# Output projection, norms and routing of layer one of a two-layer model as one chunk pipeline; the experts scatter their results to the tokens; adding and the next norm by batch

## The edit

`stage_out0`, the token-major `stage_norm` and `stage_route0` become one stage, `stage_mix0`, in which PE, VectorE and ScalarE work on three chunks at a time, and in which the positions of a batch are counted by PE with running sums in PSUM. The denominators are inverted once for all chunks, in 128 partitions. The scatter of a batch is issued once that batch is placed. The tables `ROWS` and `OUT` are filled from DRAM at the start of the scores stage, where GpSimd also adds the norm's shift to x. Each row carries its token's number as a 129th element. The experts are written out without a loop; their first four weights are loaded in `stage_mix0`; the second product has the weights as its stationary operand and is transposed back; GpSimd scatters each expert's results to the tokens. `stage_merge0` reads them in order and works batch by batch through adding, norm and transposition.

```diff
+            sp.dma_start(g.ROWS[0:E0 * CAP], g.src["k_rows0"]).then_inc(tables_in, 16)
+            sp.dma_start(g.OUT[0:T], g.src["k_out0"]).then_inc(tables_in, 16)
...
             sp.wait_ge(stored[1], 16 + 64 * (NBH // 2 + 1))
...
+            for b in range(B):
+                xb = g.x[:, TB * b:TB * (b + 1), :]
+                nc.gpsimd.tensor_tensor(xb, xb, g.bc[:, 1, b:b + 1, :].to_broadcast([P, TB, D]), ALU.add).then_inc(x_shifted, 1)
...
+def stage_mix0(nc, g):
...
         block = ctx.enter_context(nc.Block())
+        picks = [None]
 
         @block.sync
         def _(sp):
-            for dst, src in ((wo[:], g.src["wo0"]), (bo[:], g.src["bo0"]), (sel[:], g.src["k_sel"])):
-                sp.dma_start(dst, src).then_inc(w_in, 16)
+            heads = g.NUM[1:1 + NBH].rearrange("n (h a) r q -> (n h) a r q", a=2)
+            sp.dma_start(den[:], heads[:, :, HD0, :]).then_inc(den_in, 16)
             for c in range(NC):
                 b, qh = c // 2, c % 2
                 rows = g.NUM[1 + H0 * b:1 + H0 * (b + 1)]
                 if c >= 2:
 
-                    sp.wait_ge(tot1, c - 1)
...
+                sp.dma_start(g.w2[:, e, :, :], g.src["w2"][e]).then_inc(w_in, 16)
...
-            for c in range(NC):
-                pe.wait_ge(den3, c + 1)
+            def share(c):
+                pe.wait_ge(den_inv, 1)
                 if c >= 2:
                     pe.wait_ge(aT_done, c - 1)
-                nc.tensor.matmul(psb[:, c % 2, :], sel[:], rden[:, 2, :], start=True, stop=True).then_inc(bcast, 1)
+                nc.tensor.matmul(psb[:, c % 2, :], sel[:, c, :], rden[:, 2, :], start=True, stop=True).then_inc(bcast, 1)
+            def project(c):
                 pe.wait_ge(aT_done, c + 1)
                 if c >= 2:
-                    pe.wait_ge(o_copied, c - 1)
+                    pe.wait_ge(onorm, c - 1)
+                nc.tensor.matmul(pso[:, c % 2].rearrange("p t d -> p (t d)"), g.ones[0:1, :], bo[:].rearrange("p t d -> p (t d)"),
+                                 start=True, stop=False, skip_group_check=True)
                 for k in range(4):
-                    nc.tensor.matmul(pso[:, c % 2, k, :], aT[:, c % 2, P * k:P * (k + 1)], wo[:], start=True, stop=False)
-                    last = nc.tensor.matmul(pso[:, c % 2, k, :], g.ones[0:1, :], bo[:], start=False, stop=True)
+                    last = nc.tensor.matmul(pso[:, c % 2, k, :], aT[:, c % 2, P * k:P * (k + 1)], wo[:], start=False, stop=True,
+                                            skip_group_check=True)
                 last.then_inc(o_mm, 1)
+            def turn(c):
+                pe.wait_ge(hmod, c + 1)
+                pe.wait_ge(moved, c)
+                for k in range(4):
+                    last = nc.tensor.transpose(psT[:, P * k:P * (k + 1)], hx[:, 4 * c + k, 0:D], g.ident[:])
+                last.then_inc(turned, 1)
+            def score(c):
+                b = c // 2
+                pe.wait_ge(moved, c + 1)
+                if c % 2 == 0 and b >= 2:
...
+            def count(b):
+                pe.wait_ge(gates, b)
+                whole = psp[:, 0:NE].rearrange("p (t e) -> p t e", e=E0)
+                for t in range(TB * b):
+                    nc.tensor.matmul(whole, one[:], oneh[:, t:t + 1, :].to_broadcast([P, TB, E0]), start=(t == 0), stop=False,
+                                     skip_group_check=True)
+                pe.wait_ge(hot_done, b + 1)
+                nc.tensor.matmul(whole, tri[:], oneh[:, TB * b:TB * (b + 1), :], start=(b == 0), stop=False, skip_group_check=True)
+                for t in range(TB - 1):
+                    last = nc.tensor.matmul(whole[:, t + 1:, :], one[:], oneh[:, TB * b + t:TB * b + t + 1, :].to_broadcast(
+                        [P, TB - 1 - t, E0]), start=False, stop=(t == TB - 2), skip_group_check=True)
+                last.then_inc(counts, 1)
+            pe.wait_ge(const_in, 16 * len(consts))
+            share(0)
+            for k in range(NC + 2):
+                if k < NC:
+                    project(k)
+                if k + 1 < NC:
+                    share(k + 1)
+                if k >= 2:
+                    turn(k - 2)
+                    score(k - 2)
+                if k >= 4 and k % 2 == 0:
+                    count((k - 4) // 2)
+            count(B - 1)
 
         @block.scalar
         def _(act):
-            for c in range(NC):
-                act.wait_ge(o_mm, c + 1)
-                nc.scalar.activation(o[:, 4 * c:4 * c + 4, :], pso[:, c % 2, :, :], ACT.Copy).then_inc(o_copied, 1)
-            act.wait_ge(veps, 1)
...
+            for k in range(NC + 2):
+                if k >= 2:
+                    move(k - 2)
+                if 1 <= k <= NC:
+                    sqrt(1, k - 1, xveps, xroot)
+                if k < NC:
+                    sqrt(0, k, veps, root)
+                if 1 <= k <= NC:
+                    norm_x(k - 1)
+                if k < NC:
+                    norm_o(k)
+            act.wait_ge(picked, B)
+            nc.scalar.activation(lg[:], ex[:], ACT.Exp).then_inc(exped, 1)
...
+        @block.gpsimd
+        def _(pool):
+            pool.wait_ge(const_in, 16 * len(consts))
+            nc.gpsimd.tensor_copy(hx[:].bitcast(U32)[:, :, D:D + 1], tokbits[:].rearrange("p (t o) -> p t o", o=1)).then_inc(tok_in, 1)
+            pool.wait_ge(tok_in, 1)
+            for b in range(B):
+                pool.wait_ge(gates, b + 1)
+                pool.wait_ge(hmod, 2 * b + 2)
+                for t in range(TB * b, TB * (b + 1)):
+                    pool.indirect_dma_start(g.ROWS, bass.IndirectOffsetOnAxis(ap=g.sidx[:, t:t + 1], axis=0), hx[:, t, :],
+                                            None).then_inc(rows_out, 16)
+            pool.wait_ge(rows_out, 16 * NT)
...
+            def total(c):
+                v.wait_ge(num_in[c % 2], 32 * (c // 2 + 1))
+                nc.vector.scalar_tensor_tensor(out=tot[:, c % 2, :], in0=num[:, c % 2, 0, :], scalar=g.vsum[:, c // 2:c // 2 + 1],
+                                               in1=num[:, c % 2, 1, :], op0=ALU.add, op1=ALU.add).then_inc(tot_done, 1)
+            def divide(c):
+                v.wait_ge(tot_done, c + 1)
                 v.wait_ge(bcast, c + 1)
                 if c >= 2:
                     v.wait_ge(o_mm, c - 1)
                 nc.vector.tensor_tensor(aT[:, c % 2, :], tot[:, c % 2, :], psb[:, c % 2, :], ALU.mult).then_inc(aT_done, 1)
-            for t in range(NT):
...
+            def spread_x(c):
+                b = c // 2
+                v.wait_ge(onorm, c + 1)
+                nc.vector.tensor_tensor(o[:, c % 2], o[:, c % 2], g.bc[:, 0, b:b + 1, :].to_broadcast([P, 4, D]),
+                                        ALU.mult).then_inc(oscaled, 1)
+                v.wait_ge(oscaled, c + 1)
+                xc = g.x[:, 4 * c:4 * c + 4, :]
+                nc.vector.tensor_tensor(xc, xc, o[:, c % 2], ALU.add).then_inc(xadd, 1)
+                v.wait_ge(xadd, c + 1)
+                spread(1, c, [g.x[:, 4 * c + k, :] for k in range(4)], xstats, xaggr, xveps)
+            def modulate(c):
+                b = c // 2
+                hc = hx[:, 4 * c:4 * c + 4, 0:D]
+                v.wait_ge(xnorm, c + 1)
+                nc.vector.tensor_tensor(hc, hn[:, c % 2], g.bc[:, 2, b:b + 1, :].to_broadcast([P, 4, D]), ALU.mult).then_inc(hscaled, 1)
+                v.wait_ge(hscaled, c + 1)
+                nc.vector.tensor_tensor(hc, hc, g.bc[:, 3, b:b + 1, :].to_broadcast([P, 4, D]), ALU.add).then_inc(hmod, 1)
+            n = [0]
...
+            total(0)
+            for k in range(NC + 2):
+                if k < NC:
+                    divide(k)
+                if k >= 2:
+                    modulate(k - 2)
+                if 1 <= k <= NC:
+                    spread_x(k - 1)
+                if k < NC:
+                    spread_o(k)
+                if k >= 4 and k % 2 == 0:
+                    pick((k - 4) // 2)
+                if 1 <= k <= NC:
+                    invert(1, k - 1, xroot, xrinv, xshifted)
+                if k + 1 < NC:
+                    total(k + 1)
+                if k < NC:
+                    invert(0, k, root, rinv, shifted)
+                if k >= 4 and k % 2 == 0:
+                    place((k - 4) // 2)
+            pick(B - 1)
+            place(B - 1)
...
+def stage_experts0(nc, g):
...
+            sp.dma_start(b2[:], g.src["b2"]).then_inc(bias_in, 16)
+            for e in range(NW0, E0):
+                w = e % NW0
+                sp.wait_ge(hid_mm, e - NW0 + 1)
+                sp.dma_start(w1[:, w, :], g.src["w1"][e]).then_inc(w_in[w], 16)
+                sp.wait_ge(v_mm, e - NW0 + 1)
+                sp.dma_start(w2[:, w, :, :], g.src["w2"][e]).then_inc(w_in[w], 16)
+                sp.wait_ge(y_out[(e - NR) % NY], 16 * NB * ((e - NR) // NY + 1))
+                sp.dma_start(rows[:, e % NR, :, :], ROWS[e]).then_inc(rows_in[e % NR], 16)
 
         @block.tensor
         def _(pe):
```

(202 more changed lines are left out.)

379 lines of the change are left out of this document (159 added, 220 removed).

## The program it belongs to

```python
# end of _L0_attn_ref: w are the attention weights, 16 heads of 8
w = w / (jnp.sum(w, axis=-1, keepdims=True) + 1e-10)
out = jnp.einsum('bhij,bhjd->bhid', w, v)
out = out.transpose(0, 2, 1, 3).reshape(B, L, D) @ Wo.T + bo
mu = jnp.mean(out, axis=-1, keepdims=True)
var = jnp.mean(jnp.square(out - mu), axis=-1, keepdims=True)
attn = (out - mu) / jnp.sqrt(var + 1e-05) * gamma + beta

x = x + ga * attn
h = _layernorm(x, axis=-1) * (1 + cb) + sb
x = x + gb * _L0_ffn_ref(h, ...)
h = _layernorm(x, axis=-1) * (1 + ca1) + sa1      # into the attention of layer two

# _L0_ffn_ref: 4096 tokens, 16 experts, cap = 256 tokens each, top 1
score = jax.nn.softmax(xf @ Wg + bg, axis=-1)
gate, idx = jnp.max(score, axis=-1), jnp.argmax(score, axis=-1)
onehot = jax.nn.one_hot(idx, n_exp, dtype=jnp.int32)
pos = jnp.sum((jnp.cumsum(onehot, axis=0) - 1) * onehot, axis=-1)
keep = pos < cap
safe_pos = jnp.where(keep, pos, cap - 1)
buf = jnp.zeros((n_exp, cap, d), x.dtype).at[idx, safe_pos].add(jnp.where(keep[:, None], xf, 0.0))
h = jax.nn.relu(jnp.einsum('ecd,edh->ech', buf, W1) + b1[:, None, :])
y = jnp.einsum('ech,ehd->ecd', h, W2) + b2[:, None, :]
out = jnp.where(keep[:, None], y[idx, safe_pos] * gate[:, None], 0.0)
```

## Where the time went without the edit

| what | value |
|---|---|
| time, median of 3 runs (range) | 5079.92 us (5079.5 to 5082.59) |
| the profiled execution | 5080.47 us, its span 5078.6 us |
| TensorE products (PE) busy | 4343.3 us, 86% |
| VectorE (DVE) busy | 4161.7 us, 82% |
| ScalarE (ACT) busy | 3514.6 us, 69% |
| GpSimd (POOL) busy | 737.5 us, 15% |

### Its profile

One profiled execution on the slowest core, in us unless ns is written; L12 is line 12 of the kernel. 1 busy time (PEld: TensorE's weight loads), 2 busy tenths in 40 slices (PEclk: granted clock), 3 DMA queues, 4 the chain that ended last, 5 costly groups with the idle time before them and its releaser, 6 DMA issues. The chain is left out here.

```text
span 5078.6 us, 95507 instructions
## 1 busy us (share of the span) xinstructions
PE 4343.3 (86%) x32082; PEld 1866.4 (37%) x32082; DVE 4161.7 (82%) x4753; ACT 3514.6 (69%) x4398; POOL 737.5 (15%) x728
## 2 busy tenths in 40 slices
PE   4299999999999999999999995373999999999687
PEld 3133333333333333333333333351555555555454
DVE  6799999999999999999999997325666666666578
ACT  1199999999999999999999991001444444444221
POOL 1200000000000000000000000203444444444100
PEclk7599999999999999999999995586999999999789
DMA  3411111111111111111111111030000000000000
GB/s 112 121 37 36 34 31 33 35 36 36 36 36 36 35 33 33 32 36 36 36 36 36 36 25 39 32 102 20 4 3 2 4 3 3 3 3 2 2 8 21
DMA packets 95834, 158.25 MB, mean 31 GB/s; under 512 B 21040, under 2 KB 64090, under 8 KB 88958
## 3 DMA queue, kind: packets, MB, share of 16 engines
q1 hardware_dynamic: 89278, 149.90, 13.2%
q0 software_dynamic: 2048, 4.20, 0.3%
q10 hardware_dynamic: 4352, 2.10, 0.1%
HBM read 118.30 MB, written 37.82 MB: 31 GB/s over the span
## 5 line engine op out<-in xcount | busy, mean ns | idle before, releaser
L592 ACT ACTIVATE wave<-ps_steps 128x1024 f32<-128x1024 f32 x2560 | 2490.6, 1465 | 20.6 <-PE ps_steps L548 20.6
L633 DVE SCALAR_TENSOR_TENSOR acc<-wave,acur,acc 128x2048 f32<-128x2048 f32 x1024 | 2407.9, 2351 | 53.6 <-ACT wave L592 17.5
L548 PE MATMUL ps_steps<-mrow,kneg 52*128 52x512 bf16 x5120 | 993.1, 385 | 66.6 <-ACT wave L592 50.9
L548 PE MATMUL ps_steps<-qst,kneg 52*128 52x512 bf16 x5120 | 971.9, 376 | 0.0
L548 PE MATMUL ps_steps<-mrow,kst 52*128 52x512 bf16 x5120 | 971.9, 376 | 0.0
L548 PE MATMUL ps_steps<-qst,kst 52*128 52x512 bf16 x5120 | 971.7, 376 | 0.0
L1262 ACT ACTIVATE pr<-ps_s,nb 128x640 f32<-128x640 f32 (+7 forms) x512 | 375.3, 737 | 548.7 <-DVE nb L1306 547.6
L1282 POOL TENSOR_TENSOR pr<-pr,ri 128x640 f32<-128x640 f32 (+7 forms) x512 | 577.7, 1146 | 659.7 <-DVE ri L1311 658.9
L1306 DVE TENSOR_REDUCE nb<-ps_s 128x1 f32<-128x640 f32 (+7 forms) x512 | 364.0, 752 | 368.7 <-PE ps_s L1148 368.7
L548 PEld LDWEIGHTS ps_steps<-mrow,kneg 52*128 52x128 bf16 x5120 | 245.9, 93 | 1058.0 <-ACT wave L592 1023.8
L580 ACT ACTIVATE wt<-acc 128x2048 f32<-128x2048 f32 x257 | 606.1, 2358 | 3.1 <-DVE acc L633 3.1
(11 more groups left out here) (242 smaller groups left out, 3177.5 us busy)
## 6 DMA issues: line engine op xcount, KB each, us to landing
qst<-qs SPq DMA_DIRECT2D x128, 240.0 KB
qst<-qs SPq DMA_DIRECT2D x128, 160.0 KB
qs<-qp SPq DMA_DIRECT2D x120, 128.0 KB, 2.3
qst<-qs SPq DMA_DIRECT2D x128, 80.0 KB
w<-in_w SPq DMA_DIRECT2D x32, 256.0 KB
ks<-kp SPq DMA_DIRECT2D x48, 128.0 KB, 2.3
kst<-ks SPq DMA_DIRECT2D x128, 48.0 KB
kneg<-ks SPq DMA_DIRECT2D x128, 48.0 KB
```

Source lines behind the costliest of these rows:

```text
L548: last = nc.tensor.matmul(ps[:, slot[m], a, :], k, q, start=start, stop=stop, skip_group_check=True)
L592: nc.scalar.activation(wave[:, f, qh, :, :], ps[:, slot[m], :, :], ACT.Sin, scale=TURN).then_inc(sines, 1)
L633: nc.vector.scalar_tensor_tensor(out=total, in0=wave[:, f], scalar=acur[:, w, f:f + 1], in1=total, op0=ALU.mult, op1=ALU.add).then_inc(sum ...
```

## A guess before measuring

The prediction took 419 us of stages to be bound by order, not one engine. Savings of 80 + 16 + 33 - 5 = 124 us, lowered to 119 for stalls, gave 4961 us, range 4930 to 4995 us.

## On the chip

Faster: a run takes 3.3% less time than it did.

| what | before | after |
|---|---|---|
| time, median of 4 runs (range) | 5081.26 us (5079.5 to 5083.21) | 4913.16 us (4907.1 to 4914.89) |
| ratio to before | 1 | 0.9667, 95% interval 0.965 to 0.9684 |
| span of the profiled execution | 5078.6 us | 4913.1 us |

The kernel became 3.3% faster, 168 us by the medians.

What follows compares the result with a forecast made beforehand.

Steps and rivals of the forecast that it cites:

- What bounds the kernel there: From first division to second attention's first memset, 419 us: stages wait for one another, bound by order, not one engine.
- The chunk pipeline: Denominators to experts' start, 231 us before: about 14 us a chunk, 112 for eight, about 150 in all, 80 saved.
- Its other terms: Same part: 10 us of filling, and 30 us for the last chunk's way and the last eight scatters.
- The forecast's part: The stretch priced for the chunk pipeline: from 3078.7 to the experts' first instruction at 3309.6, 231 us before.
- The 14 us: PE per chunk: three sets of four small fp32 products, plus 5 us for two wide products and the counting add.
- The 0.4 us: Unit cost on PE in the chunk pipeline: four small fp32 products cost about 8 x 0.4 = 3.2 us.
- The experts: Experts, 119 us before: row buffers come free only after their scatter, 6 us an expert; 103 in all, 16 saved.
- Adding and next norm: First gather to next attention, 69 us before: ordered loads, four batches of 6 us and a tail, 36; 33 saved.
- The tables: Ahead of the scores stage's first loads: 4.2 MB of table copies cost 5 us.
- the way to the other side: Scores stage, about 2,800 us, runs 4.5% slower from copies and GpSimd's additions: 126 us more, about 5087 us; slower: chance 0.02.
- The allowance of 5 us for stalls: Whole change: stalls of the in-order pipeline may take some of the 124 us saving, so 119 was said.
- The three gains: Savings foretold for chunk pipeline, experts, and adding with next norm: 80, 16 and 33 us.

## Looking back

### Why the prediction was wrong

**The main cause.** The change made the kernel 168 us faster, and 119 of them come from the part from the first work on the denominators to the first expert's hidden values, where three chunks now run at a time: 121.9 us in place of 241.1. With the same instructions but each chunk alone, the kernel took 4995.8 us instead of 4913.2, 83 us more. Its products were busy 12 us longer, at a lower granted clock; the rest is lost overlap. With the scatters held back until the last index, it took 4946.4 us, so some 33 us are the hiding of 24 scatters behind the chunks. With a bias product put back after every projection it took 4935.3 us: the removal of these small products is worth 22 us, part of which is the granted clock, 0.53 there and 0.65 here. The three figures are of single steps taken back and do not add up.

**Whether the clock did it.** From the first work on the denominators to the first expert's hidden values the granted clock was 0.50 before and 0.63 after. But a plain round (from one chunk's division to the next, without placing a batch) took 9.4 us with the clock at 0.50 throughout and 9.2 us at 0.63. For the rounds with placing, 10.9 us at 0.74 and 0.75, no such pair is there; VectorE is busy 10.1 us of each.

**What bounds the kernel there: right.** The prediction said that order, not an engine, bound these stages. VectorE had waited 36.4 us for the logits and 45.7 us for the scatters and the end of their stage; both waits are gone, and one of 22.5 us, for the last batch's scatters and the first expert, is left.

**The chunk pipeline, foretold at 14 us a chunk and 80 us saved: the step that failed.** The chunks follow each other after 9.2 us, and after 10.9 where a batch is also placed; the seven rounds took 63.5 us, 9.1 each, where seven of 14 make 98. The part saved 119 us, 39 more than said. Its other terms were nearly right: filling took 7.6 us where 10 was said, and from one round behind the last division to the first load of an expert's rows 33 us passed where 30 was said. The forecast's part ended where the experts' stage begins; cut there in both kernels, at 3309.60 us before and at the first load of an expert's rows, 3190.83 us, after, the three savings are 118, 19 and 30 us, which changes nothing of this. The 14 us were a sum of PE alone: three sets of four fp32 products at 8 x 0.4 us and 5 us for the wide ones and the counting, which make 14.6. In the plain round PE took 1.9 us for the projection, 1.1 for the transposition, 1.1 for the scores and 3.5 for the two wide products, 7.5 us in all. The reasons are in its timeline.

- The 0.4 us was a group's busy time by its number of records, 19.1 us by 48. One record is busy 0.50 us, and they started 0.36 us apart (PE's timeline of the kernel before, two records a row):

```profile
3103.04 0.80 PE L690 MATMUL pso<-wo,aT 128*128 128x128 f32 x2 [0.83 <-DVE aT L723]
3103.77 0.79 PE L691 MATMUL pso<-bo,ones 1*128 1x128 f32 x2
3104.49 0.80 PE L690 MATMUL pso<-wo,aT 128*128 128x128 f32 x2
```

  The Trainium skill, "Perfetto Trace Analysis", Identifying the Most-Contended Engine, says that the busy share of products does not measure well how close this engine is to its peak, because products are pipelined and look smaller in the trace. The rows here agree that busy time is not the cost, but in them it is the larger of the two, 0.50 us against 0.36.
- Even the 0.36 us belonged to the neighbours. Before, every projection stood between bias products with one row of weights. In the changed kernel four projections in a row take 1.9 us, 0.23 us a record, at the same granted clock of 0.50. With the bias products put back between them the records came 0.36 us apart again, and a plain round at that clock took 11.5 us instead of 9.4.
- Not every set is eight records at this clock. Four transpositions are four records and take 1.06 us. Four score products took 1.89 us at a granted clock of 0.50 and 1.06 us at 0.98, which is what they had in the plain round that is added up here.

A second question had not been asked at all: what closes the round. It is a ring from the division over projection, spreading and transposition to ScalarE's move, to the square roots queued behind it and to VectorE's inversion. With eight more transpositions a chunk the kernel took 16.5 us more: a plain round grew by 1.1 us where the transpositions took 0.8 us more, and by 1.7 where they took 1.7 more. 1.6 us more of VectorE's work a chunk left a plain round at 9.0 us and lengthened one with placing from 10.9 to 12.4 us.

**The experts, foretold at 103 us for 119: nearly right, with its mechanism.** The stretch behind the first hidden values shrank from 109.2 to 91.8 us, 17 saved against 16 foretold; from the first load of rows to the first ordered load of results it is 100.4 us. (Sixteen experts of 6 us are 96; where the other 7 of the 103 came from was not said.) The row buffers do come free late. The queue that loads the rows waited for the scatters into `outd` before each of its twelve later loads (waits of SyncE's queue, 3200 to 3290 us: total, times, longest):

```profile
SPq L1020 <- DMA outd<-y,rows: 51.4, 12, 6.4
```

And PE waits for an expert's rows, 1.0 to 1.6 us each from 3229 to 3256 us (PE's timeline of the changed kernel):

```profile
3234.74 0.44 PE L1030 MATMUL ps_t<-ident,rows 128*128 128x128 f32 x2 [1.07 <-DMA rows<-rowsd]
...
3240.03 0.44 PE L1030 MATMUL ps_t<-ident,rows 128*128 128x128 f32 x2 [1.17 <-DMA rows<-rowsd]
```

An expert takes 5.2 to 5.4 us there, where 6 was said; over all sixteen it is 5.7.

**Adding and next norm, foretold at 36 us, 33 saved: right.** It took 38.8 us, 30 saved; a batch takes 6.5 us on VectorE.

**The tables, foretold to cost 5 us: wrong, they cost next to nothing.** The scores stage took 2813.06 us before and 2813.18 after, and began 0.5 us later. Its first loads wait in any case for memsets; the copies were issued 16 us ahead of them (221 and 237 us). With that the way to the other side, a slower scores stage, did not come about.

**The allowance of 5 us for stalls** went the wrong way. The three gains with the right chunk term would have been 119 + 17 + 30 = 166 us. The range was drawn around a sum whose largest term rested on one row, read for an instruction stream that the change itself took away.

### What to carry to other kernels

Take what a product costs from the distance between starts, and from a stretch in which its neighbours are those it will have: the same projection cost 0.72 us between bias products and 0.47 us among its like. A pipeline of chunks on engines with in-order queues was priced by its rings here, and not by the busiest engine: follow one result round to the same instruction of the next chunk. Ahead of a pass that needs all indices, see whether a batch has all it needs by itself: counts that run on in PSUM let 24 of 32 scatters leave early here.

### What the runs showed of the hardware

- Fp32 products of 128 rows and of one row of weights in turn come 0.36 us a record at a granted clock of 0.50 (1.2 GHz), those of 128 rows alone 0.23 us. The weight loads themselves are as long in both cases, 311 ns for 128 rows and 308 ns for one row in the kernel before. The Trainium skill, "TensorE: Matmul & The Clock Gate", LDWEIGHTS (loading the stationary operand), says that the length goes by columns and not by rows; the trace agrees. Between the pairs the weight loader stood idle 0.22 us each time (weight loads of the kernel before). Why it waits there was not tested.

```profile
3103.76 0.50 PEld L691 LDWEIGHTS pso<-bo,ones 1*128 1x128 f32 x2 [0.22 <-issue]
3104.49 0.50 PEld L690 LDWEIGHTS pso<-wo,aT 128*128 128x128 f32 x2 [0.23 <-issue]
```

- At a granted clock of 0.50 an fp32 product with 16 moving columns cost as much as one with 128: four took 1.89 us (the scores) and 1.86 us (the projection).
- An fp32 transposition on PE is one record, and four take 1.06 us at a granted clock of 0.50; an fp32 product of the same size is two records.
- The granted clock, whose two levels are 1.2 and 2.4 GHz, averaged 0.54 of full speed from just ahead of the first inversion to the last index with the chunks one by one, 0.65 with three at a time and 0.53 with the bias products put back. PE was busy 77.2 of 173.7 us, 65.1 of 97.6 us and 89.8 of 117.9 us of these stretches.
